# Decoder block on Trainium2: four of the sixteen state weighings of each scan visit move from GpSimd to VectorE, and the written-out order of steps is laid out anew

## The chip, the cores and the metric

The kernel runs on the eight cores of one Trainium2 chip. Each core takes one batch element (256 tokens of 256 channels), and the cores exchange nothing. The metric is device time in microseconds (us) of the slowest core, from the start of the program to its end. Engines are named as the profile names them: PE is TensorE (PEld its weight loads), DVE is VectorE, ACT is ScalarE, POOL is GpSimd, SP is the queue that issues the DMAs.

## The reference, cut to what matters

A decoder block: two Mamba layers, a masked cross attention with 16 heads, and a feed-forward part with ternary weights and int8-like activations. The change touches the scan of the Mamba layers:

```python
def mamba(x, in_w, cw, cb, xp_w, dtp_w, dtp_b, A_log, Dp, out_w):
    xc, z = jnp.split(jnp.einsum('bld,ed->ble', x, in_w), 2, axis=-1)
    xc = silu(causal_depthwise_conv(xc, cw) + cb)
    dt, Bm, Cm = jnp.split(jnp.einsum('ble,re->blr', xc, xp_w), [DT_RANK, DT_RANK + D_STATE], axis=-1)
    dt = jax.nn.softplus(jnp.einsum('blr,er->ble', dt, dtp_w) + dtp_b)
    dA = jnp.exp(dt[..., None] * -jnp.exp(A_log))
    dBu = (dt * xc)[..., None] * Bm[:, :, None, :]
    def step(h, inp):
        dA_t, dBu_t, C_t = inp
        h = dA_t * h + dBu_t
        return (h, jnp.einsum('ben,bn->be', h, C_t))
    y = scan(step) + xc * Dp
    return jnp.einsum('bld,de->ble', y * silu(z), out_w)
```

Here there are 512 inner channels and 16 states for each, so a token has 512 x 16 state values, each with its own decay, input and weight C.

## The kernel before

**Tiling.** A layer's 256 tokens are two tiles of 128. One tile in one layer is a visit; there are four (v = 0, 1 in layer 0, v = 2, 3 in layer 1). The scans of a visit are cut into 16 units, numbered by slots s = 0 to 15: a unit is two states of two chunks of 128 channels, 128 partitions by 512 numbers. For each unit four engines work in turn:

- ACT, `unit_decay` (L1061): four exponentials give the decays, into the SBUF tile `decay` for even slots and the PSUM tile `d_ps` for odd ones. Two of each kind exist.
- PE, `unit_input` (L720, with L727 for the carry), gives the input in PSUM (`u_ps`) for even slots. POOL, `unit_input` (L1564), gives it in SBUF (`u_sb`) for odd slots, from `dtx` and `b_rows`; in the second tile of a layer `add_carry` (L1576) adds what the first tile left, which `carry_over` (L1551) has worked out. One input of a scan is thus always in PSUM.
- DVE, `scan` (L1224): one tensor_tensor_scan writes the unit's slice of `state` in SBUF.
- POOL, `weigh` (L1586), multiplies the state by the rows of C (`c_rows`), both in SBUF, into one of three buffers `weighted` (RING = 3). It waits until the scan is done and the add three units back has freed the buffer.
- PE, `add_unit` (L738), sums it into the PSUM bank `y_ps` by four transposing matmuls.

When the sixteenth unit is added, DVE multiplies by silu(z) (`gate`, L1239), PE turns the product and projects it out, and DVE adds the residual (L1244). Ahead of its units a visit has its own preparation: layer norm, `project_x`, `convolve` (L645), `project_rows`, `project_z` (L661), `project_dt` (L684), `b_diagonals` on DVE (L1197), softplus on ACT (L1027), `scale_x` on DVE (L1205, `dtx` = dt times x, both in SBUF), `turn_dtx` (L693), and on SP the store of the B and C rows and their broadcast loads into `b_rows` and `c_rows`. It is interleaved with the units of the visit before. During visit 0 DVE also rounds the feed-forward weights to ternary (L1250 to L1270). During visit 3 the attention of the first tile begins (row maxima on DVE, L1333; layer norms L1283 to L1322). After visit 3 come the second attention tile and the feed-forward part.

**What sets the order.** Nothing schedules at run time. One list, `ORDER`, names all steps of all engines. Each engine walks through it and issues the steps that it has a function for, in that order, and waits on semaphores inside the steps. So an engine's queue is exactly the list cut down to its steps, and a step that waits holds up everything behind it on its engine. `weigh_done` counts weighed units; `y_added` counts added ones; `scanned` counts scans. The second visit's scan of a slot waits until the visit before has weighed that slot.

Of the kernel before, what the change touches and what calls it, by code (L numbers as in the profile page):

```python
# [11 lines left out]
ALU = mybir.AluOpType  # L12
# [5 lines left out]
P = 128  # L18
# [10 lines left out]
W = P  # L29
# [7 lines left out]
RING = 3  # L37
DECAYS = 2
# [51 lines left out]
    ("mean_weights",), ("project_values",), ("copy_x", 1, 0), ("quantise_weights", 0, 0), ("quantise_weights", 0, 1),  # L90
    ("skip", 0), ("copy_values",), ("unit_input", 0, 1), ("unit_decay", 0, 4), ("quantise_weights", 1, 0),
    ("convolve", 1, 0), ("copy_x", 1, 1), ("unit_input", 0, 3), ("unit_input", 0, 2), ("scan", 0, 1),
    ("convolve", 1, 1), ("quantise_weights", 1, 1), ("unit_input", 0, 5), ("unit_decay", 0, 5), ("silus", 1),
    ("scan", 0, 2), ("unit_input", 0, 4), ("scan", 0, 3), ("weigh", 0, 0), ("unit_input", 0, 6), ("scan", 0, 4),
    ("weigh", 0, 1), ("project_rows", 1), ("copy_rows", 1), ("scan", 0, 5), ("weigh", 0, 2), ("silu_z", 0),
    ("turn_rows", 1), ("project_dt", 1), ("b_diagonals", 1), ("unit_input", 0, 7), ("add_unit", 0, 0),
    ("add_unit", 0, 1), ("project_z", 1), ("quantise_weights", 0, 2), ("softplus", 1), ("first_exponents", 1),
    ("unit_input", 0, 9), ("quantise_weights", 1, 2), ("first_decays", 1), ("unit_input", 0, 8), ("negative_A", 1),
    ("carry_over", 1, 0), ("unit_decay", 0, 6), ("add_unit", 0, 2), ("weigh", 0, 3), ("scale_x", 1),
    ("unit_decay", 0, 7), ("unit_decay", 0, 8), ("weigh", 0, 4), ("add_unit", 0, 3), ("copy_z", 1), ("scan", 0, 6),  # L100
    ("unit_decay", 0, 9), ("weigh", 0, 5), ("add_unit", 0, 4), ("turn_dtx", 1), ("scan", 0, 7), ("unit_decay", 0, 10),
    ("weigh", 0, 6), ("add_unit", 0, 5), ("unit_input", 0, 10), ("scan", 0, 8), ("unit_decay", 0, 11),
    ("weigh", 0, 7), ("scan", 0, 9), ("unit_input", 0, 12), ("unit_decay", 0, 12), ("unit_input", 0, 11),
    ("add_unit", 0, 6), ("scan", 0, 10), ("unit_decay", 0, 13), ("add_unit", 0, 7), ("weigh", 0, 8), ("scan", 0, 11),
    ("unit_decay", 0, 14), ("unit_input", 0, 13), ("add_unit", 0, 8), ("scan", 0, 12), ("unit_decay", 0, 15),
    ("unit_input", 0, 14), ("unit_input", 0, 15), ("scan", 0, 13), ("unit_decay", 1, 0), ("weigh", 0, 9),
    ("scan", 0, 14), ("copy_dtxT", 1), ("unit_decay", 1, 1), ("unit_input", 1, 0), ("weigh", 0, 10), ("scan", 0, 15),
    ("unit_decay", 1, 2), ("add_unit", 0, 9), ("weigh", 0, 11), ("add_unit", 0, 10), ("unit_decay", 1, 3),
    ("weigh", 0, 12), ("add_unit", 0, 11), ("weigh", 0, 13), ("add_unit", 0, 12), ("weigh", 0, 14),
    ("add_unit", 0, 13), ("weigh", 0, 15), ("add_unit", 0, 14), ("unit_input", 1, 1), ("add_unit", 0, 15),  # L110
    ("gate", 0), ("unit_input", 1, 3), ("scan", 1, 0), ("turn_gated", 0), ("unit_input", 1, 2), ("copy_gated", 0),
    ("add_carry", 1, 1), ("add_carry", 1, 3), ("unit_decay", 1, 4), ("scan", 1, 1), ("carry_over", 1, 1),
    ("weigh", 1, 0), ("project_out", 0), ("scan", 1, 2), ("unit_decay", 1, 5), ("weigh", 1, 1), ("unit_decay", 1, 6),
    ("unit_input", 1, 4), ("add_out", 0), ("weigh", 1, 2), ("statistics", 2), ("skip", 1), ("root", 2),
    ("scan", 1, 3), ("add_unit", 1, 0), ("unit_input", 1, 5), ("normalise", 2), ("add_unit", 1, 1), ("scan", 1, 4),
    ("add_unit", 1, 2), ("unit_input", 1, 7), ("turn_x", 2), ("unit_input", 1, 6), ("copy_hT", 2),
    ("unit_decay", 1, 7), ("add_carry", 1, 5), ("carry_over", 1, 2), ("project_x", 2, 0), ("scan", 1, 5),
    ("carry_over", 1, 3), ("add_carry", 1, 7), ("unit_decay", 1, 8), ("weigh", 1, 3), ("project_x", 2, 1),
    ("scan", 1, 6), ("unit_decay", 1, 9), ("weigh", 1, 4), ("add_unit", 1, 3), ("scan", 1, 7), ("unit_input", 1, 8),
# [5 lines left out]
    ("project_rows", 2), ("weigh", 1, 8), ("unit_input", 1, 12), ("weigh", 1, 9), ("copy_rows", 2), ("turn_rows", 2),
    ("project_dt", 2), ("b_diagonals", 2), ("weigh", 1, 10), ("unit_input", 1, 14), ("softplus", 2),
    ("unit_input", 1, 15), ("scale_x", 2), ("add_unit", 1, 8), ("add_unit", 1, 9), ("unit_decay", 1, 13),
    ("add_carry", 1, 13), ("scan", 1, 12), ("turn_dtx", 2), ("add_carry", 1, 15), ("weigh", 1, 11),
    ("add_unit", 1, 10), ("unit_decay", 1, 14), ("project_z", 2), ("scan", 1, 13), ("weigh", 1, 12), ("copy_dtxT", 2),
    ("scan", 1, 14), ("unit_decay", 1, 15), ("weigh", 1, 13), ("add_unit", 1, 11), ("add_unit", 1, 12),  # L130
    ("unit_decay", 2, 0), ("scan", 1, 15), ("unit_input", 2, 0), ("weigh", 1, 14), ("unit_decay", 2, 1),
    ("add_unit", 1, 13), ("scan", 2, 0), ("weigh", 1, 15), ("add_unit", 1, 14), ("unit_decay", 2, 2), ("copy_z", 2),
    ("unit_input", 2, 1), ("add_unit", 1, 15), ("unit_decay", 2, 3), ("unit_input", 2, 2), ("gate", 1),
    ("unit_input", 2, 3), ("scan", 2, 1), ("turn_gated", 1), ("unit_input", 2, 4), ("copy_gated", 1), ("weigh", 2, 0),
# [81 lines left out]
def decoder_block(nc, ctx, d):  # L216
# [1472 lines left out]
```

## Time and profile before

| what | value |
|---|---|
| time, median of 2 runs (both) | 241.78 us (239.05 and 244.5) |
| the profiled execution's own time | 239.05 us |
| its span, slowest core (core 2) | 237.3 us |
| spans of the eight cores | 228.9 to 237.3 us |
| busy: PE, DVE, ACT, POOL | 184.4, 156.6, 154.2, 144.4 us |

The profile is one execution. The span runs from a core's first to its last instruction, and the execution's time has 1.75 us around it. A busy share is an average over stages with different limits; what a stage is worth is read from windows, timelines and waits of that stage. In a timeline row the first number is the start in us from the start of the span, the second how long it took; square brackets give the engine's idle time before it and what ended it. "x3" behind a row means three instructions merged in one row.

### The profile page before, as it was taken

The page shows a single profiled execution, that of the slowest core. Times are in us where ns is not written, and L with a number is a line of the kernel's source. Part 1 is how long each engine was busy: PE and PEld are TensorE (multiplying, and loading weights), DVE is VectorE, ACT ScalarE, POOL GpSimd, SP SyncE. Part 2 cuts the span into 40 slices and gives each one's busy share as a digit, 9 for nine tenths or more (in the row PEclk, how much of TensorE's full clock was granted, in tenths as well). Part 3 has the DMA queues.
Part 4 walks back from the last instruction along what each step waited for, and adds up shares of the span by engine and source line. Part 5 has one row for each costly group of instructions (what it writes and reads, how often), then busy time and mean ns, then how long its engine had stood idle before and what let it go on. Part 6 is the DMA issues. An engine that isn't in the chain of part 4 may idle for free.

```text
span 237.3 us, 3643 instructions; the slowest of 8 cores (228.9 to 237.3 us)
## 1 busy us (share of the span) xinstructions
PE 184.4 (78%) x1187; PEld 144.3 (61%) x1187; DVE 156.6 (66%) x244; ACT 154.2 (65%) x451; POOL 144.4 (61%) x167
## 2 busy tenths in 40 slices
PE   2996998696589998898997874999987684649270
PEld 0675896474369997677884763686756354429140
DVE  1109799979056756999555487777455856896635
ACT  2577858999344997988987880589563579603100
POOL 6800319899996999999999898869903000000002
PEclk9997999979959999999999999599999999555755
DMA  6995998480000001600003900000000000000001
GB/s 102 293 313 133 283 281 261 138 342 1 0 0 0 3 0 37 235 0 0 3 2 57 318 30 0 1 0 3 0 0 0 3 1 0 3 1 0 0 0 44
DMA packets 7462, 17.13 MB, mean 72 GB/s; under 512 B 866, under 2 KB 4850, under 8 KB 6804
## 3 DMA queue, kind: packets, MB, share of 16 engines
q1 hardware_dynamic: 7444, 16.91, 23.8%
q8 instruction: 9, 0.15, 0.3%
q14 instruction: 9, 0.07, 0.1%
HBM read 16.58 MB, written 0.33 MB: 71 GB/s over the span
## 4 chain that ended last, share of the span: by engine, by line
PE 41%; ACT 17%; DVE 13%; POOL 13%; issue 10%; DMA 4%; POOLq 0%; ACTq 0%; DVEq 0%
POOL weighted L1586 7%; PE u_ps L720 6%; PE y_ps L738 5%; PE bank L645 5%; ACT c_rows L1107 4%; ACT decay L1061 3%; DMA b_rows<-bc_rows_dram 3%; ACT d_ps L1061 2%; PE bank L631 2%; POOL u_sb L1564 2%; PE d_ps L909 2%; PE bank L670 2%; DVE state L1419 2%; PE bank L823 2%; PE y_ps L661 2%
## 5 line engine op out<-in xcount | busy, mean ns | idle before, releaser
L1586 POOL TENSOR_TENSOR weighted<-state,c_rows 128x512 f32<-128x512 f32 x64 | 80.2, 1279 | 5.6 <-DVE state L1224 3.1
L1564 POOL TENSOR_TENSOR u_sb<-dtx,b_rows 128x512 f32<-128x512 f32 x32 | 42.0, 1330 | 21.7 <-DMA b_rows<-bc_rows_dram 16.9
L738 PE MATMUL y_ps<-ident,weighted 128*128 128x128 f32 x256 | 38.3, 289 | 8.7 <-POOL weighted L1586 8.5
L1224 DVE TENSOR_TENSOR_SCAN state<-d_ps,u_sb 128x512 f32<-128x512 f32 x32 | 38.6, 1207 | 9.2 <-issue 3.3
L1224 DVE TENSOR_TENSOR_SCAN state<-decay,u_ps 128x512 f32<-128x512 f32 x32 | 38.5, 1203 | 6.6 <-PE u_ps L720 5.2
L1061 ACT ACTIVATE decay<-dt,negA 128x127 f32<-128x127 f32 x128 | 40.6, 392 | 1.3 <-DVE state L1224 1.3
L1061 ACT ACTIVATE d_ps<-dt,negA 128x127 f32<-128x127 f32 x128 | 39.4, 358 | 2.3 <-DVE state L1224 2.2
L1600 POOL TENSOR_TENSOR ln_rstd<-ln_var,minus_half 128x1 f32<-128x1 f32 x8 | 4.9, 618 | 57.2 <-DVE ln_var L1287 57.2
L738 PEld LDWEIGHTS y_ps<-ident,weighted 128*128 128x128 f32 x256 | 30.5, 148 | 14.0 <-POOL weighted L1586 12.2
L720 PE MATMUL u_ps<-b_diag,dtxT 128*128 128x256 f32 x128 | 35.7, 407 | 3.6 <-ACT dtxT L1041 1.8
L720 PEld LDWEIGHTS u_ps<-b_diag,dtxT 128*128 128x128 f32 x128 | 23.9, 204 | 8.1 <-DVE state L1224 2.9
L645 PE MATMUL bank<-conv_in,conv_diag 128*128 128x128 f32 x128 | 15.4, 276 | 0.4 <-ACT conv_in L991 0.4
L645 PEld LDWEIGHTS bank<-conv_in,conv_diag 128*128 128x128 f32 x128 | 14.8, 192 | 0.7 <-issue 0.6
L1107 ACT ACTIVATE c_rows<-bank,negmax 128x256 f32<-128x256 f32 x20 | 9.2, 474 | 4.3 <-DVE negmax L1333 4.3
L1239 DVE TENSOR_TENSOR gated<-y_ps,zs 128x512 f32<-128x512 f32 x4 | 2.8, 691 | 13.5 <-PE y_ps L738 13.5
L1197 DVE TENSOR_TENSOR b_diag<-ident,bank 128x1024 f32<-128x1024 f32 x4 | 4.8, 1207 | 9.6 <-PE bank L677 9.6
L1333 DVE TENSOR_REDUCE negmax<-bank 128x2 f32<-128x512 f32 x10 | 6.4, 683 | 6.4 <-PE bank L826 6.4
L631 PEld LDWEIGHTS bank<-hT,w_in 128*128 128x128 f32 x64 | 8.6, 209 | 1.1 <-ACT hT L984 0.7
L631 PE MATMUL bank<-hT,w_in 128*128 128x128 f32 x64 | 8.8, 293 | 0.3 <-ACT hT L984 0.2
L661 PE MATMUL y_ps<-w_mix,hT 128*128 128x512 f32 x16 | 7.6, 600 | 0.0
L835 PE MATMUL bank<-ident,c_rows 128*128 128x128 f32 x40 | 6.2, 283 | 1.4 <-ACT c_rows L1107 1.2
L727 PEld LDWEIGHTS u_ps<-carry,ident 128*128 128x128 f32 x32 | 6.3, 199 | 1.6 <-POOL carry L1551 0.7
(214 smaller groups left out, 333.8 us busy)
## 6 DMA issues: line engine op xcount, KB each, us to landing
c_rows<-bc_rows_dram SPq DMA_DIRECT2D x4, 1024.0 KB, 8.0
state<-in_ffn_w SPq DMA_DIRECT2D x2, 1024.0 KB, 12.7
b_rows<-bc_rows_dram SPq DMA_DIRECT2D x4, 512.0 KB, 5.1
w_mix<-in_w_mix SPq DMA_DIRECT2D x2, 674.0 KB
w_out<-in_w_out SPq DMA_DIRECT2D x2, 512.0 KB, 12.4
conv_diag<-in_tap_diag SPq DMA_DIRECT2D x1, 1024.0 KB, 8.4
conv_diag<-in_ffn_diag SPq DMA_DIRECT2D x1, 768.0 KB, 10.8
w_in<-in_w_in SPq DMA_DIRECT2D x1, 522.0 KB, 10.0
```

Of the source, the lines that this page charges most:

```text
L631: mm = pe.matmul(half_bank(half)[:, e % 2 * W:(e % 2 + 1) * W], w_in[layer(v)][:, k * E + e * P:k * E + (e + 1) * P], hT[:, k, :], start=( ...
L645: mm = pe.matmul(half_bank(half)[:, e % 2 * W:(e % 2 + 1) * W], conv_diag[:, e * CONV + c, :], conv_in[layer(v)][:, e, tile(v) * W + c:til ...
L661: mm = pe.matmul(y_ps[v % 2][:, :], hT[:, k, :], w_mix[layer(v)][:, W_Z + k * E:W_Z + (k + 1) * E], start=(k == 0), stop=(k == KD - 1))
L720: mm = pe.matmul(u_ps[g % 2][:, e * 2 * W:(e + 1) * 2 * W], dtxT[v % 2][:, (chunk(s) + e) * P:(chunk(s) + e + 1) * P], b_diag[v % 2][:, 2 ...
L727: mm = pe.matmul(u_ps[g % 2][:, :].rearrange("p (c l) -> p c l", l=W)[:, :, 0], ident[:, :], carry[:, pair(s), chunk(s):chunk(s) + 2, :].r ...
L738: mm = pe.matmul(y_ps[v % 2][:, (chunk(s) + e) * P:(chunk(s) + e + 1) * P], weighted[g % RING][:, e, n, :], ident[:, :], start=False, stop ...
L1061: a = nc.scalar.activation((decay if on_pe(s) else d_ps)[g // 2 % DECAYS][:, e, n, 1:], dt[v % 2][:, chunk(s) + e, 1:], ACT.Exp, scale=neg ...
L1107: a = nc.scalar.activation(probs[i % AHEAD][:, h, :], pair_bank(t, u)[:, h * L:(h + 1) * L], ACT.Exp, bias=negmax[i % AHEAD][:, h:h + 1], ...
L1224: nc.vector.tensor_tensor_scan(state[:, slot(s), :, :].rearrange("p c l -> p (c l)"), (decay if on_pe(s) else d_ps)[g // 2 % DECAYS][:, :, ...
L1333: nc.vector.tensor_reduce(negmax[i % AHEAD][:, :], pair_bank(t, u)[:, :].rearrange("p (h l) -> p h l", h=2), AX.X, ALU.max, negate=True).t ...
L1564: nc.gpsimd.tensor_tensor(u_sb[g % 2][:, :, :, :], dtx[v % 2][:, chunk(s):chunk(s) + 2, :].unsqueeze(2).to_broadcast([P, 2, 2, W]), b_rows ...
L1586: nc.gpsimd.tensor_tensor(weighted[g % RING][:, :, :, :], state[:, slot(s), :, :].rearrange("p (e n) l -> p e n l", e=2), c_rows[v % 2][:, ...
```

## The change

A tuple `WEIGHED_BY_DVE = (9, 11, 13, 15)` names four slots. DVE gets a `weigh` of its own for them, the same multiplication with the same operands; POOL's skips them. A second semaphore, `dve_weigh_done`, counts DVE's. All waits on weighed units are split: `add_unit` waits on the engine's semaphore that weighs its slot, SP waits on both before it loads `c_rows` anew, and a scan of a slot that DVE weighs no longer waits for the weighing in the visit before, as that comes earlier on the same engine. The ring of three `weighted` buffers is still shared and goes by slot number. The list `ORDER` is replaced by a new one.

```diff
+WEIGHED_BY_DVE = (9, 11, 13, 15)
...
-    ("unit_input", 0, 14), ("unit_input", 0, 15), ("scan", 0, 13), ("unit_decay", 1, 0), ("weigh", 0, 9),
...
+    ("unit_input", 0, 15), ("unit_decay", 1, 1), ("add_unit", 0, 7), ("weigh", 0, 9), ("add_unit", 0, 8),
...
+    def dve_weighs(g):
+
+        return g // UNITS_N * len(WEIGHED_BY_DVE) + sum(s < g % UNITS_N for s in WEIGHED_BY_DVE)
+
+    def pool_weighs(g):
+
+        return g - dve_weighs(g)
+
...
-                after(sp, weigh_done, UNITS_N * (v - 1))
+                after(sp, weigh_done, pool_weighs(max(0, UNITS_N * (v - 1))))
+                after(sp, dve_weigh_done, dve_weighs(max(0, UNITS_N * (v - 1))))
...
-                pe.wait_ge(weigh_done, g + 1)
+                if s in WEIGHED_BY_DVE:
+                    pe.wait_ge(dve_weigh_done, dve_weighs(g) + 1)
+                else:
+                    pe.wait_ge(weigh_done, pool_weighs(g) + 1)
...
-                after(ve, weigh_done, g - UNITS_N + 1)
+                if v and s not in WEIGHED_BY_DVE:
+                    ve.wait_ge(weigh_done, pool_weighs(g - UNITS_N) + 1)
...
+            def weigh(v, s):
+
+                if s not in WEIGHED_BY_DVE:
+                    return
+                g = UNITS_N * v + s
+                if s == WEIGHED_BY_DVE[0]:
+                    ve.wait_ge(c_rows_loaded, 16 * v + 16)
+                after(ve, y_added, g - RING + 1)
+                ve.wait_ge(scanned, g + 1)
+                nc.vector.tensor_tensor(weighted[g % RING][:, :, :, :],
+                                        state[:, slot(s), :, :].rearrange("p (e n) l -> p e n l", e=2),
+                                        c_rows[v % 2][:, 2 * pair(s):2 * pair(s) + 2, :].unsqueeze(1).to_broadcast([P, 2, 2, W]),
+                                        ALU.mult).then_inc(dve_weigh_done, 1)
+
...
             def weigh(v, s):
 
+                if s in WEIGHED_BY_DVE:
+                    return
                 g = UNITS_N * v + s
```

On POOL, the end of visit 0 before. The number behind `weighted` is the ring buffer, `dtx0` belongs to visit 0 and `dtx1` to visit 1; the seven weighings in a row are slots 9 to 15:

```order
L1564 TENSOR_TENSOR u_sb1<-dtx0,b_rows0 128x512
L1586 TENSOR_TENSOR weighted0<-state,c_rows0 128x512
L1586 TENSOR_TENSOR weighted1<-state,c_rows0 128x512
L1586 TENSOR_TENSOR weighted2<-state,c_rows0 128x512
L1586 TENSOR_TENSOR weighted0<-state,c_rows0 128x512
L1586 TENSOR_TENSOR weighted1<-state,c_rows0 128x512
L1586 TENSOR_TENSOR weighted2<-state,c_rows0 128x512
L1586 TENSOR_TENSOR weighted0<-state,c_rows0 128x512
L1564 TENSOR_TENSOR u_sb0<-dtx1,b_rows1 128x512
```

The same place on POOL in the changed kernel, where the weighings behind the last input of visit 0 are slots 10, 12 and 14:

```order
L1619 TENSOR_TENSOR weighted2<-state,c_rows0 128x512
L1595 TENSOR_TENSOR u_sb1<-dtx0,b_rows0 128x512
L1619 TENSOR_TENSOR weighted1<-state,c_rows0 128x512
L1619 TENSOR_TENSOR weighted0<-state,c_rows0 128x512
L1619 TENSOR_TENSOR weighted2<-state,c_rows0 128x512
L1595 TENSOR_TENSOR u_sb0<-dtx1,b_rows1 128x512
```

Four weighings are gone from POOL's queue between the last input of visit 0 and the first of visit 1.

On DVE, the end of visit 0 before: the last three scans (slots 13 to 15), the gate of visit 0, the first scan of visit 1:

```order
L1224 SCALAR_TENSOR_TENSOR state<-d_ps0,u_sb0 128x512
L1224 SCALAR_TENSOR_TENSOR state<-decay1,u_ps1 128x512
L1224 SCALAR_TENSOR_TENSOR state<-d_ps1,u_sb1 128x512
L1239 TENSOR_TENSOR gated<-y_ps0,zs0 128x512
L1224 SCALAR_TENSOR_TENSOR state<-decay0,u_ps0 128x512
```

The same place on DVE in the changed kernel, where L1254 is the new weighing (slots 9, 11, 13, 15) and L1263 copies z of visit 1 out of PSUM:

```order
L1241 SCALAR_TENSOR_TENSOR state<-d_ps0,u_sb0 128x512
L1241 SCALAR_TENSOR_TENSOR state<-decay1,u_ps1 128x512
L1254 TENSOR_TENSOR weighted0<-state,c_rows0 128x512
L1254 TENSOR_TENSOR weighted2<-state,c_rows0 128x512
L1241 SCALAR_TENSOR_TENSOR state<-d_ps1,u_sb1 128x512
L1254 TENSOR_TENSOR weighted1<-state,c_rows0 128x512
L1254 TENSOR_TENSOR weighted0<-state,c_rows0 128x512
L1263 COPY zs1<-y_ps1 128x512
L1270 TENSOR_TENSOR gated<-y_ps0,zs0 128x512
L1241 SCALAR_TENSOR_TENSOR state<-decay0,u_ps0 128x512
```

Four weighings stand between the fifteenth scan and the gate, and the copy of z comes from ahead of the seventh scan to behind them.

On PE, the preparation of visit 0 before, from the convolution on (L670 is `project_rows`, L677 `turn_rows`):

```order
L645 MATMUL bank<-conv_in,conv_diag 128x128 x16
L670 MATMUL bank<-xc,w_mix 64x128 x4
L661 MATMUL y_ps<-w_mix,hT 128x512 x2
L677 MATMUL bank<-ident,low_rows 128x16
L684 MATMUL bank<-low_rows,dtw 128x128 x4
```

And in the changed kernel:

```order
L658 MATMUL bank<-conv_in,conv_diag 128x128 x16
L683 MATMUL bank<-xc,w_mix 64x128 x4
L690 MATMUL bank<-ident,low_rows 128x16
L697 MATMUL bank<-low_rows,dtw 128x128 x4
L674 MATMUL y_ps<-w_mix,hT 128x512 x2
```

The projection of z now follows that of dt.

## Rows read from the trace of the kernel before

**Rows 1.** Page of the profile: span, busy time of two engines
```profile
span 237.3 us, 3643 instructions; the slowest of 8 cores (228.9 to 237.3 us)
...
PE 184.4 (78%) x1187; PEld 144.3 (61%) x1187; DVE 156.6 (66%) x244; ACT 154.2 (65%) x451; POOL 144.4 (61%) x167
```

**Rows 2.** Spans of the cores, mean granted TensorE clock
```profile
core 1: 231.2 us, clock 0.923
core 2: 237.3 us, clock 0.890
```

**Rows 3.** Groups by line on POOL: count, busy us and mean ns, idle before
```profile
L1586 POOL TENSOR_TENSOR weighted<-state,c_rows 128x512 f32<-128x512 f32 x64 | 80.2, 1279 | 5.6 <-DVE state L1224 3.1 <-PE y_ps L738 2.3
L1564 POOL TENSOR_TENSOR u_sb<-dtx,b_rows 128x512 f32<-128x512 f32 x32 | 42.0, 1330 | 21.7 <-DMA b_rows<-bc_rows_dram 16.9 <-DVE state L1224 4.8
```

**Rows 4.** Windows of the slowest core, cut where the visits end
```profile
core 2: us, PE busy (x) PEld busy (x) DVE busy (x) ACT busy (x) POOL busy (x), PEclk, DMA share, GB/s
41.00:67.00 26.00, 17.84 (x94) 13.45 (x92) 16.92 (x16) 19.98 (x63) 25.35 (x22) 0.91 0.31 114
67.00:101.00 34.00, 31.88 (x204) 27.82 (x205) 25.22 (x26) 27.39 (x79) 31.39 (x37) 0.92 0.15 48
101.00:133.00 32.00, 28.59 (x193) 23.82 (x192) 21.26 (x24) 27.58 (x80) 30.81 (x29) 1.00 0.13 27
133.00:172.00 39.00, 33.04 (x215) 25.77 (x213) 28.59 (x36) 26.25 (x90) 34.79 (x40) 0.91 0.10 41
```

**Rows 5.** Timeline of POOL: start, length, line, count
```profile
56.80 8.64 POOL L1586 TENSOR_TENSOR weighted<-state,c_rows 128x512 f32<-128x512 f32 x7
...
88.72 3.73 POOL L1586 TENSOR_TENSOR weighted<-state,c_rows 128x512 f32<-128x512 f32 x3
...
126.11 4.33 POOL L1586 TENSOR_TENSOR weighted<-state,c_rows 128x512 f32<-128x512 f32 x3
```

**Rows 6.** Timeline of DVE: start, length, line, idle before and releaser
```profile
18.84 0.69 DVE L1205 TENSOR_TENSOR dtx<-dt,xc 128x512 f32<-128x512 f32 x1 [0.34 <-ACT dt L1027]
...
43.95 1.76 DVE L1205 TENSOR_TENSOR dtx<-dt,xc 128x512 f32<-128x512 f32 x1
...
66.64 0.69 DVE L1239 TENSOR_TENSOR gated<-y_ps,zs 128x512 f32<-128x512 f32 x1 [7.45 <-PE y_ps L738]
...
92.06 2.17 DVE L1205 TENSOR_TENSOR dtx<-dt,xc 128x512 f32<-128x512 f32 x1 [0.27 <-ACT dt L1027]
...
101.33 0.69 DVE L1239 TENSOR_TENSOR gated<-y_ps,zs 128x512 f32<-128x512 f32 x1 [0.53 <-PE y_ps L738]
...
128.49 0.83 DVE L1205 TENSOR_TENSOR dtx<-dt,xc 128x512 f32<-128x512 f32 x1
132.68 0.69 DVE L1239 TENSOR_TENSOR gated<-y_ps,zs 128x512 f32<-128x512 f32 x1 [3.36 <-PE y_ps L738]
...
144.89 2.58 DVE L1322 TENSOR_TENSOR rstd_keep<-ln_rstd,keep 128x1 f32<-128x1 f32 x1 [1.18 <-POOL ln_rstd L1600]
...
171.80 0.69 DVE L1239 TENSOR_TENSOR gated<-y_ps,zs 128x512 f32<-128x512 f32 x1 [2.14 <-PE y_ps L738]
...
180.79 0.16 DVE L1322 TENSOR_TENSOR rstd_keep<-ln_rstd,keep 128x1 f32<-128x1 f32 x1 [0.66 <-POOL ln_rstd L1600]
```

**Rows 7.** Timeline of DVE on core 1, ends of the first two visits
```profile
66.94 0.69 DVE L1239 TENSOR_TENSOR gated<-y_ps,zs 128x512 f32<-128x512 f32 x1 [7.08 <-PE y_ps L738]
...
99.42 0.69 DVE L1239 TENSOR_TENSOR gated<-y_ps,zs 128x512 f32<-128x512 f32 x1 [0.53 <-PE y_ps L738]
```

**Rows 8.** Windows of TensorE, slowest core, then core 1
```profile
68.00:72.00 4.00, 4.00 (x13) 0.50 0.00 0
...
68.00:72.00 4.00, 4.00 (x24) 1.00 0.00 0
```

**Rows 9.** Timeline of PE, start of visit 0
```profile
15.11 1.98 PE L661 MATMUL y_ps<-w_mix,hT 128*128 128x512 f32 x4
...
17.02 1.16 PE L684 MATMUL bank<-low_rows,dtw 17*128 17x128 f32 x8
```

More of the change, by code:

```diff
@@ L90 @@
[L90 to L104, printed above, removed]
@@ L110 @@
[L110 to L119, printed above, removed]
@@ L125 @@
[L125 to L134, printed above, removed]
@@ new lines @@
+    ("weigh", 1, 8), ("add_unit", 1, 7), ("copy_rows", 2), ("weigh", 1, 9), ("turn_rows", 2), ("project_dt", 2),
+    ("unit_input", 1, 13), ("unit_input", 1, 12), ("softplus", 2), ("b_diagonals", 2), ("unit_input", 1, 14),
+    ("scale_x", 2), ("add_carry", 1, 13), ("weigh", 1, 10), ("unit_decay", 1, 13), ("scan", 1, 12),
+    ("add_unit", 1, 8), ("add_unit", 1, 9), ("unit_decay", 1, 14), ("weigh", 1, 11), ("turn_dtx", 2),
+    ("unit_input", 1, 15), ("add_unit", 1, 10), ("scan", 1, 13), ("add_unit", 1, 11), ("copy_dtxT", 2),
@@ new lines @@
+    ("weigh", 2, 13), ("project_dt", 3), ("weigh", 2, 14), ("b_diagonals", 3), ("add_unit", 2, 12),
+    ("add_unit", 2, 13), ("softplus", 3), ("scale_x", 3), ("first_exponents", 3), ("weigh", 2, 15), ("turn_dtx", 3),
+    ("first_decays", 3), ("add_unit", 2, 14), ("copy_dtxT", 3), ("carry_over", 3, 0), ("add_unit", 2, 15),
+    ("offset_x", 0), ("unit_decay", 3, 0), ("unit_input", 3, 0), ("gate", 2), ("unit_input", 3, 1),
+    ("unit_decay", 3, 1), ("unit_input", 3, 2), ("scan", 3, 0), ("add_carry", 3, 1), ("unit_decay", 3, 2),
@@ new lines @@
+    ("scores", 0, 2), ("weigh", 3, 12), ("weigh", 3, 13), ("offset_x", 1), ("add_unit", 3, 11), ("scan", 3, 15),
+    ("add_unit", 3, 12), ("weigh", 3, 14), ("weigh_values", 0, 0), ("maximum", 0, 4), ("maximum", 0, 5),
+    ("add_bias", 0), ("exps", 0, 4), ("add_unit", 3, 13), ("weigh", 3, 15), ("add_unit", 3, 14), ("exps", 0, 5),
+    ("turn_probs", 0, 4), ("add_unit", 3, 15), ("copy_probs", 0, 4), ("turn_probs", 0, 5), ("gate", 3),
+    ("copy_probs", 0, 5), ("turn_gated", 3), ("scores", 0, 3), ("copy_gated", 3), ("project_out", 3),
@@ L1481, in _ @@
                                     ALU.add).then_inc(parity_ready, 1)
-            parts = {"statistics": statistics, "b_diagonals": b_diagonals, "scale_x": scale_x, "scan": scan, "copy_z": copy_z, "gate": gate, "add_out": add_out,
+            parts = {"statistics": statistics, "b_diagonals": b_diagonals, "scale_x": scale_x, "scan": scan, "weigh": weigh, "copy_z": copy_z, "gate": gate, "add_out": add_out,
                      "sum_weights": sum_weights, "mean_weights": mean_weights, "quantise_weights": quantise_weights,
```

197 lines of the change are left out of this document (110 added, 87 removed).

## The prediction

> **What bounds the kernel now.** I read the page first, then the spans of the cores, then the groups by line, windows cut at the ends of the visits, and last the timelines there. On the page no engine is full: POOL, the one that is relieved, is busy 144.4 of 237.3 us, the least of the four [rows 1]. That average is of no use, since most of POOL's work lies between 41 and 172 us. Cut by visit it reads otherwise: POOL is busy 25.35 of 26, 31.39 of 34, 30.81 of 32 and 34.79 of 39 us [rows 4]. Through the first three visits POOL is the bound, with PE close behind (31.88 of 34, 28.59 of 32), and DVE has room: it is busy 25.22 of 34 and 21.26 of 32 us. The reader is to see in the groups what fills POOL: 64 weighings at 1279 ns and 32 inputs at 1330 ns, with only 5.6 us of idle time ahead of all the weighings [rows 3]. The gates, where a visit's sum is complete, lie at 66.64, 101.33, 132.68 and 171.80 us; ahead of the first DVE stood idle 7.45 us, waiting for adds that waited for POOL's last seven weighings, 8.64 us in a row [rows 5, 6].
>
> The slowest core also lost time to its clock: from 68 to 72 us it was granted 0.50 (the 1.2 GHz level) where core 1 had 1.00 (2.4 GHz) [rows 8], right after the stretch in which PE waited for each weighing. Core 1 passed visit 1 in 99.42 - 66.94 = 32.5 us, the slowest core in 34.7 us, and core 1's span is 6.1 us shorter at a clock of 0.923 against 0.890 [rows 2, 6, 7].
>
> **POOL's saving.** Sixteen weighings leave POOL, four in each visit. Seven in a row took 8.64 us, so a weighing is worth 1.23 us of POOL's time [rows 5]: 4.9 us a visit, 19.7 us in all. Not all of it is free, as follows.
>
> **DVE's cost.** The trace of before has no weighing on DVE. The nearest row is `dtx`, also a product of two 128x512 fp32 tiles in SBUF. It took 0.69 us at 18.84 us, while POOL was idle, but 1.76, 2.17 and 0.83 us in the other three visits, where POOL worked [rows 6]. So it waits for POOL. And POOL waits for it: three weighings beside the `dtx` of 128.49 us took 4.33 us where three others took 3.73 [rows 5], 0.60 us more, which is about that product's own length. The lower bound is thus 0.69 us for a weighing on DVE; the mean of the three busy ones is 1.59 us, which I take; 2.17 us is the longest of them. The upper bound is the tiny product at 144.89 us: 2.58 us for a 128x1 operation that took 0.16 us at 180.79 us, so 2.42 us of waiting, two of POOL's operations [rows 6]. With 0.69 us of own work that makes 3.1 us. POOL's give-back is 0 to 0.60 us for each weighing; I take 0.55, 2.2 us a visit. POOL's net saving is 4.9 - 2.2 = 2.7 us a visit, DVE's new load 4 x 1.59 = 6.4 us.
>
> The Trainium skill (SBUF — State Buffer, "Who interferes with whom") says that a VectorE instruction with two SBUF inputs and a GpSimd one that reads SBUF exclude each other for a whole instruction, and that who issues first has it. The rows agree on the exclusion, not on the turn: 2.58 us is longer than the rest of one POOL operation. By the rule alone a DVE weighing would wait half of a 1.23 us operation on average, 0.69 + 0.62 = 1.31 us, and the sum below would be about 1 us lower.
>
> **Visit by visit, on the slowest core.**
> - Start. Moving the projection of z (1.98 us on PE) behind that of dt lets dt start when its rows are there, about 1 us before 17.02 us [rows 9]. The projection then stands before `turn_dtx`, which gives some of it back, and DVE's rounding of weights follows at its own pace. I take 0.5 us off; 0 to 1.
> - Visit 0. POOL's last weighing ended at 56.80 + 8.64 = 65.44 us [rows 5]; less 4.9, plus 2.2 is 62.7, and the gate 1.2 us later as before, at 63.9. DVE: its scans ended 7.45 us ahead of 66.64, at 59.2. The four weighings add 6.4 us; the moved copy costs nothing, as it only changes place. So DVE is done at 65.6. The later one counts: 1.0 us off; with 0.69 us each the POOL end decides, 2.7 off. I take 1.5.
> - Visit 1. POOL could be 2.7 us faster. DVE would be busy 25.2 + 6.4 = 31.6 us [rows 4] of 34.7 - 2.7 = 32.0: nearly full, and it cannot be full, as its scans wait for inputs and decays. Behind a waiting DVE weighing stand the next scan, hence PE's and POOL's next inputs (each needs the scan of the second unit of its kind back), ACT's decays, and POOL's own weighing two slots on (it needs the add of DVE's). I take 1.5 us off.
> - Visit 2. DVE 21.3 + 6.4 = 27.7 us, no bound. POOL alone would allow 31.4 - 2.7 = 28.7 us, where PE's 28.6 us [rows 4] stand against it. I take 1.0 us off.
> - Visit 3. POOL is busy 34.8 of 39 us, so it bounds only parts; DVE gets 28.6 + 6.4 = 35.0 us with the attention's maxima. I take 1.0 us off.
> - After visit 3 the work is the same, in nearly the same order: 0.
>
> Splitting semaphores adds waits on PE and SP only where one stood before; SP's two waits ask for weighings two visits back, long done: 0.
>
> The sum is 0.5 + 1.5 + 1.5 + 1.0 + 1.0 = 5.5 us. From the profiled execution's own time of 239.05 us that gives 233.5 us. That execution is the faster of two; their median is 241.78, so against the median it would be 8.3 us less. All shares below are against 239.05.
>
> **The rivals.**
> - *DVE loses its turn.* Where POOL has its next operation ready at once, DVE waits for two, as at 144.89 us. Each weighing then costs 3.1 us, a visit 12.4. DVE would need 25.2 + 12.4 = 37.6, 21.3 + 12.4 = 33.7 and 28.6 + 12.4 = 41.0 us against visits of 34.7, 31.4 and 39.1: 2.9, 2.3 and 1.9 us late, and the first gate comes at 59.2 + 12.4 = 71.6, 5 us late. Sum 12.1 us slower: 251. It decides from the wait at which visit 1 is full: (34.7 - 25.2) / 4 = 2.4 us a weighing, 1.7 of it waiting. For it: two of the four waits read are over or near that (2.42 and 2.17 - 0.69 = 1.48). Against it: the other two are 1.07 and 0.14, and POOL with four operations fewer has gaps.
> - *Another engine takes over.* POOL is relieved, but PE and the chain of scans keep the visits 1 to 3 as long as they are, and only the start and visit 0 gain: 239.05 - 2.0 = 237. For it: PE busy 31.88 of 34. Against it: part of that is matmuls that are stretched by half clock.
> - *The clock comes back too.* Adds then come from two engines in turn at the end of visit 0, PE idles less there, and the slowest core passes visit 1 like core 1: 34.7 - 32.5 = 2.2 us more off, and as much again in visit 3, where it also lost to core 1: 229. For it: core 1 shows it possible. Against it: some core of eight is likely to be caught somewhere.
> - The change may not do what it says if POOL's next weighing stands waiting for DVE's through the ring of three; that ends in one of the first two.
>
> **How the numbers follow.** Chances: forecast 0.40 (its own spread 231 to 236), another engine 0.26, the clock 0.16, DVE loses its turn 0.18 in degrees from 240 to 251. The range goes to 227 below, where the clock and the lower bound of DVE's cost come together, and to 243 above, which takes in the milder half of the lost turns. About 2 per cent, or 4.8 us, is what can be told from no change: below 234.3 lie some six tenths of the forecast, all of the clock's and a little of the second rival, 0.24 + 0.16 + 0.05 = 0.45; above 243.8 some six tenths of the lost turns and a little for a core that falls to half clock more often, 0.11 + 0.04 = 0.15; within them 0.40.
>
> **What would show it.** In the profile after: 48 weighings on POOL near 1.3 us; 16 on DVE with a mean near 1.6 us and a spread from 0.7 to 2.2; gates at about 64.6, 97.8, 128.2 and 166.3 us; DVE's idle time ahead of the first gate gone; POOL busy some 30 us a visit. The prediction is wrong in its largest term if DVE's weighings average over 2.4 us, if visit 1 is not under 34 us, or if POOL shows new idle time whose releaser is an add of a slot that DVE weighed.

## The result, and the profile after

The changed kernel takes 233.19 us (median of 13 runs, 230.78 to 239.78) against 241.45 us of the kernel before (12 runs): a ratio of 0.968 with a 95% interval of 0.964 to 0.973. Every ratio here compares undisturbed executions alone, because in some executions of either kernel part of the cores run at a granted clock near 0.80 and the time is some per cent longer. The profiled execution after took 230.78 us with a span of 229.0 us, 8.3 us less than the one shown of before. Timed once more, the ratio was 0.965 (0.959 to 0.972).

The page of the changed kernel, span and busy times, then three groups by line (L1619 is POOL's weighing, L1254 DVE's, L1595 POOL's input):

```profile
span 229.0 us, 3645 instructions; the slowest of 8 cores (225.2 to 229.0 us)
...
PE 180.9 (79%) x1187; PEld 141.6 (62%) x1187; DVE 169.9 (74%) x260; ACT 154.4 (67%) x451; POOL 129.5 (57%) x151
...
L1619 POOL TENSOR_TENSOR weighted<-state,c_rows 128x512 f32<-128x512 f32 x48 | 61.3, 1296 | 5.6 <-PE y_ps L754 3.6
L1595 POOL TENSOR_TENSOR u_sb<-dtx,b_rows 128x512 f32<-128x512 f32 x32 | 44.6, 1402 | 24.0 <-DMA b_rows<-bc_rows_dram 19.5
...
L1254 DVE TENSOR_TENSOR weighted<-state,c_rows 128x512 f32<-128x512 f32 x16 | 16.8, 1047 | 4.3 <-PE y_ps L754 3.2
```

POOL has lost sixteen weighings and 14.9 us of busy time against [rows 1], DVE has gained 13.3 us. DVE's weighing took 1.05 us in the mean here, 1.08 us over the eight cores. POOL's own are hardly longer: 1296 against 1279 ns, and its inputs 1402 against 1330 ns [rows 3], 3.1 us for all 80.

The windows of the slowest core after, cut at its gates (66.37, 99.14, 128.45 and 163.21 us):

```profile
core 1: us, PE busy (x) PEld busy (x) DVE busy (x) ACT busy (x) POOL busy (x), PEclk, DMA share, GB/s
66.40:99.20 32.80, 29.54 (x203) 25.70 (x203) 27.67 (x30) 28.67 (x84) 29.24 (x35) 1.00 0.16 50
99.20:128.50 29.30, 27.12 (x184) 22.93 (x185) 25.18 (x30) 25.13 (x71) 26.72 (x25) 1.00 0.09 18
128.50:163.20 34.70, 30.14 (x198) 23.37 (x198) 32.08 (x39) 27.66 (x95) 30.86 (x36) 1.00 0.15 56
```

The same windows of the kernel before on core 1, one of those that kept the full clock there (gates at 66.94, 99.42, 130.86 and 166.29 us):

```profile
core 1: us, PE busy (x) PEld busy (x) DVE busy (x) ACT busy (x) POOL busy (x), PEclk, DMA share, GB/s
67.00:99.40 32.40, 29.90 (x206) 26.24 (x207) 25.53 (x26) 27.76 (x80) 32.32 (x38) 1.00 0.18 50
99.40:130.90 31.50, 28.03 (x189) 23.26 (x189) 20.98 (x24) 27.15 (x78) 31.02 (x29) 1.00 0.19 57
130.90:166.30 35.40, 31.32 (x214) 24.00 (x213) 28.06 (x36) 26.78 (x91) 33.73 (x40) 1.00 0.07 18
```

The reader is to see two things. POOL was busy 32.32 of 32.4 us in visit 1 before and is busy 29.24 of 32.8 us now, and the visit is no shorter: 3.6 us of time that POOL is not busy bought nothing there. In visit 2 it bought 2.1 us. Second, these rows have a granted clock of 1.00 throughout, and the slowest core before had 0.92 and 0.91 in visits 1 and 3 [rows 4]. By part, from the gates:

| us | to gate 0 | visit 1 | visit 2 | visit 3 | rest |
|---|---|---|---|---|---|
| before, slowest core | 66.6 | 34.7 | 31.4 | 39.1 | 65.5 |
| before, core 1 | 66.9 | 32.5 | 31.4 | 35.4 | 64.9 |
| after, slowest core | 66.4 | 32.8 | 29.3 | 34.8 | 65.8 |
| before, all cores | mean 67.3 | 32.5 to 34.7 | 31.3 to 31.4 | 35.3 to 39.1 | 64.8 to 65.5 |
| after, all cores | mean 64.9 | 32.8 | 29.3 | 34.4 to 36.7 | 64.2 to 66.6 |

DVE's timeline after, weighings and gates of the first three visits:

```profile
59.20 0.67 DVE L1254 TENSOR_TENSOR weighted<-state,c_rows 128x512 f32<-128x512 f32 x1
60.61 1.43 DVE L1254 TENSOR_TENSOR weighted<-state,c_rows 128x512 f32<-128x512 f32 x1 [0.75 <-PE y_ps L754]
...
63.09 0.85 DVE L1254 TENSOR_TENSOR weighted<-state,c_rows 128x512 f32<-128x512 f32 x1
64.15 1.47 DVE L1254 TENSOR_TENSOR weighted<-state,c_rows 128x512 f32<-128x512 f32 x1 [0.20 <-PE y_ps L754]
...
66.37 0.69 DVE L1270 TENSOR_TENSOR gated<-y_ps,zs 128x512 f32<-128x512 f32 x1
...
86.86 1.36 DVE L1254 TENSOR_TENSOR weighted<-state,c_rows 128x512 f32<-128x512 f32 x1 [0.66 <-issue]
...
94.30 0.69 DVE L1254 TENSOR_TENSOR weighted<-state,c_rows 128x512 f32<-128x512 f32 x1
...
117.19 1.82 DVE L1254 TENSOR_TENSOR weighted<-state,c_rows 128x512 f32<-128x512 f32 x1
...
123.92 0.69 DVE L1254 TENSOR_TENSOR weighted<-state,c_rows 128x512 f32<-128x512 f32 x1 [1.94 <-PE y_ps L754]
```

The 7.45 us that DVE stood idle ahead of the first gate [rows 6] are gone. Nine of the sixteen take 0.66 to 0.85 us, the product and hardly a wait; the others are up to 1.2 us longer than the shortest. POOL shows a little new idle time: ahead of its weighings it waited 3.6 us for adds, against 2.3 us in the slowest core before, and some of it stands ahead of slots 12 and 14, whose buffer is freed by the add of a unit that DVE weighed (0.64 us in visit 0, 1.30 us in visit 2).

### The profile page after: what moved, and what is told of

Read it like the earlier page. It is cut to its first block, busy times and chain, and to the rows that moved or that the text cites. A ratio compares the mean times of both kernels' runs of the same rounds, so it can differ in the third digit from the quotient of the medians.

```text
span 229.0 us, 3645 instructions; the slowest of 8 cores (225.2 to 229.0 us)
## 1 busy us (share of the span) xinstructions
PE 180.9 (79%) x1187; PEld 141.6 (62%) x1187; DVE 169.9 (74%) x260; ACT 154.4 (67%) x451; POOL 129.5 (57%) x151
## 4 chain that ended last, share of the span: by engine, by line
ACT 25%; PE 22%; POOL 18%; DVE 12%; issue 12%; DMA 7%; SPq 1%; POOLq 0%; ACTq 0%; DVEq 0%
POOL weighted L1619 10%; ACT d_ps L1077 5%; POOL u_sb L1595 5%; DMA dtw<-in_dtw 4%; ACT decay L1077 4%; ACT c_rows L1123 4%; DVE state L1241 3%; DMA b_rows<-bc_rows_dram 3%; ACT L1013 2%; PE d_ps L925 2%; PE y_ps L674 2%; DVE state L1450 2%; PE u_ps L955 2%; ACT xc L1016 2%; PE y_ps L754 2%
## 5 line engine op out<-in xcount | busy, mean ns | idle before, releaser
L1619 POOL TENSOR_TENSOR weighted<-state,c_rows 128x512 f32<-128x512 f32 x48 | 61.3, 1296 | 5.6 <-PE y_ps L754 3.6
L1595 POOL TENSOR_TENSOR u_sb<-dtx,b_rows 128x512 f32<-128x512 f32 x32 | 44.6, 1402 | 24.0 <-DMA b_rows<-bc_rows_dram 19.5
L754 PE MATMUL y_ps<-ident,weighted 128*128 128x128 f32 x256 | 36.5, 279 | 3.6 <-POOL weighted L1619 2.9
L733 PE MATMUL u_ps<-b_diag,dtxT 128*128 128x256 f32 x128 | 35.3, 405 | 3.1 <-DVE state L1241 1.9
L754 PEld LDWEIGHTS y_ps<-ident,weighted 128*128 128x128 f32 x256 | 29.2, 143 | 8.4 <-POOL weighted L1619 5.3
L1254 DVE TENSOR_TENSOR weighted<-state,c_rows 128x512 f32<-128x512 f32 x16 | 16.8, 1047 | 4.3 <-PE y_ps L754 3.2
L644 PEld LDWEIGHTS bank<-hT,w_in 128*128 128x128 f32 x64 | 9.2, 223 | 1.2 <-ACT hT L1000 0.6
L644 PE MATMUL bank<-hT,w_in 128*128 128x128 f32 x64 | 9.4, 306 | 0.2 <-ACT hT L1000 0.2
L674 PE MATMUL y_ps<-w_mix,hT 128*128 128x512 f32 x16 | 8.4, 650 | 0.0
L778 PE MATMUL bank<-w_out,gT 128*128 128x256 f32 x24 | 5.9, 388 | 2.0 <-ACT gT L1084 2.0
## 6 DMA issues: line engine op xcount, KB each, us to landing
w_out<-in_w_out SPq DMA_DIRECT2D x2, 512.0 KB, 14.9
```

The source lines that it names most:

```text
L644: mm = pe.matmul(half_bank(half)[:, e % 2 * W:(e % 2 + 1) * W], w_in[layer(v)][:, k * E + e * P:k * E + (e + 1) * P], hT[:, k, :], start=( ...
L674: mm = pe.matmul(y_ps[v % 2][:, :], hT[:, k, :], w_mix[layer(v)][:, W_Z + k * E:W_Z + (k + 1) * E], start=(k == 0), stop=(k == KD - 1))
L733: mm = pe.matmul(u_ps[g % 2][:, e * 2 * W:(e + 1) * 2 * W], dtxT[v % 2][:, (chunk(s) + e) * P:(chunk(s) + e + 1) * P], b_diag[v % 2][:, 2 ...
L754: mm = pe.matmul(y_ps[v % 2][:, (chunk(s) + e) * P:(chunk(s) + e + 1) * P], weighted[g % RING][:, e, n, :], ident[:, :], start=False, stop ...
L1254: nc.vector.tensor_tensor(weighted[g % RING][:, :, :, :], state[:, slot(s), :, :].rearrange("p (e n) l -> p e n l", e=2), c_rows[v % 2][:, ...
L1595: nc.gpsimd.tensor_tensor(u_sb[g % 2][:, :, :, :], dtx[v % 2][:, chunk(s):chunk(s) + 2, :].unsqueeze(2).to_broadcast([P, 2, 2, W]), b_rows ...
```

## The experiments

**Which half of the change pays.** The list alone, with all weighings on POOL. Where the new list has a weighing ahead of that of a lower slot, the two stand in order of slots here:

```diff
-WEIGHED_BY_DVE = (9, 11, 13, 15)
+WEIGHED_BY_DVE = ()
```

> The new order of steps with all sixteen weighings of a visit on POOL (where two weighings stood swapped in the list, they stand in order of slots). If moving the weighings to VectorE is what pays, this is as slow as before or slower: POOL has its 1.23 us a weighing back, 240 us, ratio 1.00 or above, and the weighings of slots 9 to 15 end visit 0 with VectorE idle before the gate again. If the new order alone pays, the ratio is near the changed kernel's 0.97.

Measured: 245.09 us (median of 4), ratio 1.015 (0.996 to 1.034). Visit 1 took 34.0 us or more, visit 2 32.2 to 33.3 us, visit 3 36.8 to 38.3 us, and DVE again stood idle ahead of the first gate (8.0 us on core 2). The new order alone gains nothing; the interval does not exclude that it is no slower than before.

The move alone, with the old list (the changed kernel's code, `ORDER` of before):

> The old order of steps with the four weighings of a visit on VectorE, each at the place where the list had it for POOL. If the move of the weighings pays whatever the order, ratio near 0.97 to 0.98. If the new order is needed, because a weighing on VectorE that is queued early holds up the scans behind it, ratio 0.99 or above and new idle time of VectorE ahead of its weighings, ended by adds on PE.

Measured: 242.18 us, ratio 0.995 (0.986 to 1.005). The move alone gives next to nothing, as the second expectation had it, but not by the waits that it named: DVE stood idle only 1.4 us for adds ahead of its weighings (core 0). Visit 2 fell to 30.0 us on seven cores, but visit 1 took 34.0 us on all, 1.5 more than on a core that kept its clock before. The DVE timeline in visit 1, and POOL's at the same time, on core 7:

```profile
86.73 1.22 DVE L1239 TENSOR_TENSOR_SCAN state<-d_ps,u_sb 128x512 f32<-128x512 f32 x1 [0.27 <-POOL u_sb L1605]
87.87 4.27 DVE L1252 TENSOR_TENSOR weighted<-state,c_rows 128x512 f32<-128x512 f32 x1
92.06 1.21 DVE L1211 TENSOR_TENSOR b_diag<-ident,bank 128x1024 f32<-128x1024 f32 x1
```

```profile
87.86 2.49 POOL L1617 TENSOR_TENSOR weighted<-state,c_rows 128x512 f32<-128x512 f32 x2
90.31 1.27 POOL L1593 TENSOR_TENSOR u_sb<-dtx,b_rows 128x512 f32<-128x512 f32 x1
91.54 0.81 POOL L1605 TENSOR_TENSOR u_sb<-u_sb,carry 128x4 f32<-128x4 f32 x2
...
95.15 1.56 POOL L1617 TENSOR_TENSOR weighted<-state,c_rows 128x512 f32<-128x512 f32 x1 [2.80 <-PE y_ps L752]
```

DVE asked at 87.87 us, and three POOL operations went ahead of it, two of which began after it had asked. It had its turn at about 91.5 us. That is the first rival of the prediction, with 3.6 us of waiting in place of 2.4. The last row is its fourth rival, the ring of three: POOL's weighing of slot 12 waits 2.80 us for the add of slot 9, the unit that DVE weighed late. Over the whole run POOL waited 7.0 to 12.7 us for adds ahead of its weighings, against 0.2 to 2.3 us before and 3.5 to 4.0 us in the changed kernel. To see whether the lost turn is on the path, that one weighing was replaced by a copy with one SBUF input (arguments shortened):

```diff
+                if g == UNITS_N + 9:
+                    nc.vector.tensor_reduce(weighted[...], state[...].unsqueeze(2), AX.X, ALU.add).then_inc(dve_weigh_done, 1)
+                    return
```

> The old order with the weighings on VectorE, but that of slot 9 in visit 1 replaced by a copy with one input in SBUF (the product with C is left out for that slot). With the product it took 4.27 us there on every core, of which 3.6 us is waiting while POOL's operations went ahead one after another, and visit 1 took 34.0 us. Theory: that lost turn is on the path. Then the copy takes 0.68 us and visit 1 falls by 1.5 us or more, below 32.5. Rival: the old order makes visit 1 slow in another way; then the copy is short and visit 1 stays above 33.5 us.

Measured: the copy took 0.66 us and visit 1 32.36 to 32.47 us on the eight cores, against 33.94 to 34.05, and in place of POOL's wait of 2.80 us stands one of 1.07 us for a scan. The lost turn cost 1.55 us. In the new order the weighing of slot 9 in visit 1 took 1.36 us.

The four kernels side by side, each stage on the core that was shortest in it, which leaves the clock out as far as it can be:

| us | second scan to gate 0 | visit 1 | visit 2 | visit 3 | sum |
|---|---|---|---|---|---|
| before | 32.8 | 32.5 | 31.3 | 35.3 | 131.9 |
| new list alone | 32.9 | 34.0 | 32.2 | 36.8 | 135.9 |
| move alone | 31.5 | 33.9 | 30.0 | 36.1 | 131.5 |
| both | 30.6 | 32.8 | 29.3 | 34.4 | 127.1 |

The new list costs 4 us as long as POOL weighs all units, and is worth as much once DVE weighs four. Why it costs time alone was not looked into. The clock adds to this: with the move alone, visit 3 took 36.1 us on two cores and 37.8 to 41.1 us on the six whose granted clock fell there, and the slowest core sets the time.

**What exclusion still costs the changed kernel.** All sixteen weighings of DVE as copies (arguments shortened):

```diff
-                nc.vector.tensor_tensor(weighted[g % RING][:, :, :, :], state[...], c_rows[...], ALU.mult)
+                nc.vector.tensor_reduce(weighted[...], state[...].unsqueeze(2), AX.X, ALU.add)
```

> The changed kernel with VectorE's weighing replaced by a reduction over an axis of one element, which copies the state into the weighted buffer: one input in SBUF, and the product with the rows of C is left out for slots 9, 11, 13 and 15. If exclusion between VectorE and POOL still costs, VectorE's sixteen take 0.68 us each in place of 1.05 (5.9 us less in all), POOL's operations beside them fall back to 1.25 us, and the time falls by 1 to 3 us (ratio 0.955 to 0.965). If other chains set the pace, the operations are shorter all the same and the time stays within 0.5 us of the changed kernel.

Measured: 230.81 us, ratio 0.957 (0.943 to 0.971), an interval that overlaps the changed kernel's, so the stages have to tell. The copies took 0.69 us (median), and POOL's 80 operations 2.5 us less in all (mean of the cores). Visit 1 is 32.2 us (0.5 less), visit 2 29.0 (0.3 less), visit 3 34.1 to 34.6 (34.4 to 36.7 in the changed kernel); from the second scan to the first gate 30.0 to 30.3 us on seven cores against 30.6. So of DVE's 5.9 us, some 1.5 us are on the path.

**What sets visit 1.** Half of the exponentials of slots 4 to 11 of visit 1 left out, in the changed kernel and in the one before:

```diff
-                    for n in range(2):
+                    for n in range(1 if v == 1 and 4 <= s < 12 else 2):
```

> The changed kernel without half of the exponentials of slots 4 to 11 of visit 1 (16 of 64 instructions of 0.3 us step; those decays are left as they were). Theory: once POOL is relieved, ACT's chain of decays sets visit 1 in the changed kernel, so visit 1 falls from 32.8 us by 1.5 to 3.5 us, down to what POOL and PE need (29 to 31 us). Rival: the exclusion between VectorE and POOL, or PE, sets it; then visit 1 stays within 0.5 us of 32.8.

> The kernel before with the same half of visit 1's exponentials left out. Theory: POOL sets visit 1 before the change (busy 32.3 of 32.4 us on an undisturbed core), so visit 1 stays at 32.5 us within 0.5 us. Rival: ACT set it before too; then it falls by 1.5 us or more.

Measured after: visit 1 took 30.7 us on all eight cores, 2.1 less. Measured before: 32.48 us on the one core (core 3) that had the full clock throughout the visit, against 32.5 us, so no gain; the seven others, whose clock was low at its start, took 33.7 to 34.3. Windows of the first kernel (core 1), then of the second (core 3):

```profile
62.90:93.60 30.70, 28.97 (x203) 25.67 (x203) 26.78 (x29) 23.67 (x65) 29.90 (x35) 1.00 0.17 53
```

```profile
68.00:101.00 33.00, 30.40 (x210) 26.52 (x209) 25.89 (x27) 23.88 (x65) 32.92 (x38) 1.00 0.19 49
```

Before, POOL is busy 32.92 of 33 us with ACT at 23.88: POOL sets the visit. With ACT relieved in the changed kernel, POOL is full again, 29.90 of 30.7 us. Where ACT stood in the way shows in the last 24 us of the visit on core 1, in the kernel before and then in the changed one:

```profile
75.00:99.40 24.40, 22.68 (x160) 19.53 (x159) 17.95 (x15) 22.92 (x66) 24.40 (x27) 1.00 0.24 67
```

```profile
74.90:99.20 24.30, 22.50 (x159) 19.32 (x157) 19.77 (x19) 22.94 (x67) 20.96 (x22) 1.00 0.22 67
```

POOL was full there (24.40 us) and is not now (20.96), and ACT, which had 22.92 us before, has 22.94 of 24.3: the same work in the same time. PE is nearly as busy (22.50 us), but the time fell when exponentials alone were left out.

**The start.** The projection of z of visit 0 moved behind that of dt, in the kernel before:

> The kernel before with one step moved, the projection of z of visit 0 behind that of dt. Prediction's term for the start: dt's matmuls about 1 us earlier, of which 0.5 us reach the first gate. Against it: the loads of b_rows land between 27 and 30 us whatever PE does and VectorE's rounding of weights sets the pace up to 36 us; then the mean over the cores of the first gate (67.3 us before) moves by less than the spread of the cores, 2 us, and what can be read is only where the first scans and the rounding start relative to the landing of the first load.

Inconclusive for the time. The mean first gate was 66.5 us against 67.3, but the kernel with visit 1's exponentials halved, which is that of before up to there, had 66.8. The second scan, which stands ahead of the last step of the first rounding of weights, began at 34.24 us in the mean of the cores before and at 34.16 us in the changed kernel.

**The clock.** Two fillers behind each of the last seven adds of visit 0, in the kernel before:

```diff
                 mm.then_inc(y_added, 1)
+                if v == 0 and s >= 9:
+                    pe.wait_ge(z_copied, 2)
+                    keep_clock(y_ps[1], 2)
```

> The kernel before, with two bf16 matmuls of 128x512 into the idle bank y_ps1 behind each of the last seven adds of visit 0, where PE waits 0.57 us for each weighing. Theory: a part of what the change gave on the slowest core is that no core falls to half clock around 65 us. Then here no core shows a granted clock under 1.00 from 64 to 76 us, visit 1 takes 32.5 us on all cores (34.7, 34.1 and 33.7 us on three of them before), and the time is 1 to 2 us below that of before (ratio 0.992 to 0.996). Rival: the clock of these cores has no part in it; then visit 1 keeps its spread over the cores and the ratio is 1.00.

> The kernel before with the fourteen fillers at the end of visit 0 once more, timed in more rounds, as its first timing gave no ratio. The first look showed visit 1 at 32.5 us on all eight cores. Theory: that clock loss is a part of the change's gain on the slowest core: ratio 0.985 to 0.996, visit 1 again 32.5 us on all cores. Rival: other cores lose their clock later (visit 3, where three cores took 38 us), and the slowest of eight is as slow as before: ratio 0.997 to 1.005.

Measured: at first 241.94 us (median of 4), which settles nothing; the second time 238.59 us, ratio 0.982 (0.974 to 0.991), a little more than expected. Visit 1 took 32.5 us on all eight cores in the first profile, with a granted clock of 1.00 from 64 to 76 us on each; in the second 32.3 to 32.6 us on six cores and 35.7 us on two whose mean granted clock was near 0.80. Where the slowest core before was granted 0.50 [rows 8], a row of core 1 there reads:

```profile
68.00:72.00 4.00, 3.56 (x22) 1.00 0.00 0
```

So with no work taken from POOL, fillers alone gave 1.8 per cent where the change gave 3.2, with wide intervals. That doesn't make it a part of fixed size in the change, as each moves waits about.

**A version that beats both.** The changed kernel still runs at half clock for most of its last 35 us (0.55 in the mean of core 1 from 194 to 229 us). There 50 fillers went into the idle bank `u_ps[0]`:

```diff
+                    filled = {("turn_probs", 1, 7): 3, ("turn_recip", 1): 3, ("weigh_values", 1, 1): 6, ("project_o", 1): 4,
+                              ("turn_largest", 0): 6, ("scale_rows", 0): 4, ("turn_tokens", 1): 3, ("tap", 1): 10,
+                              ("turn_largest", 1): 6, ("scale_rows", 1): 5}.get((what, *where), 0)
+                    if filled:
+                        pe.wait_ge(pT_copied, PAIRS + 6)
+                        keep_clock(u_ps[0], filled)
```

> The changed kernel with bf16 matmuls of 128x512 into the idle bank u_ps0, three to ten of them (50 in all), at ten places of the last 40 us, where PE waits and the granted clock is 0.50. Theory: those matmuls keep the clock at 1.00, so the convolution on PE there (5.0 us) takes 2.5 to 3 us and the last projection (3.6 us) some 2 us, 3 to 6 us off in all: ratio to before 0.945 to 0.957. Rival: the fillers stand in the way of what they wait for, or the clock stays at 0.50 all the same; then the ratio is 0.97 or above.

Measured: 229.18 us (median of 6) against 242.99 of before on the same chip, without an interval. The last part took 61.5 to 62.9 us on all cores (64.2 to 66.6 after the change). PE's windows in the changed kernel (core 1), then in this one (core 2):

```profile
200.00:206.00 6.00, 3.01 (x18) 0.50 0.00 0
206.00:212.00 6.00, 5.67 (x31) 0.57 0.00 0
```

```profile
200.00:206.00 6.00, 4.12 (x19) 1.00 0.00 0
206.00:212.00 6.00, 5.37 (x48) 1.00 0.01 3
```

The convolution on PE went from 5.01 to 2.92 us, the last projection from 3.60 to 2.11 us. With eight more fillers in the first part of visit 3, beside the changed kernel on one chip:

> The changed kernel once more, beside the two versions with a kept clock and on their chip: ratio 0.96 to 0.975 as before, visits 1 and 2 at 32.8 and 29.3 us, the last part (gate of visit 3 to the end) 64 to 67 us.

> The changed kernel with the fillers of the last 40 us and eight more in the first part of visit 3 (bank y_ps0, two behind the first add, six behind the input of slot 6), where some cores fell to half clock. Theory: the slowest core is then one that no longer loses its clock at 138 to 146 us, visit 3 is 34.4 to 35 us on all cores (34.4 to 36.7 in the changed kernel), the last part is 61.5 to 63 us, ratio 0.94 to 0.95. Rival: fillers delay scores and adds of visit 3; then visit 3 is longer than 35 us on all cores.

Measured: the changed kernel 232.02 us, ratio 0.965 (0.959 to 0.972); the version with fillers 228.03 us, ratio 0.948 (0.942 to 0.954). Visit 3 took 34.4 to 34.6 us on seven cores and 35.9 on one, which had the full clock there, so what held that one up is open.

The profile of the changed kernel in that run holds one more thing. Its slowest core was core 4, with 232.7 us against 224.5 to 231.0. DVE's weighing of slot 9 in visit 2 on core 4, then on core 3:

```profile
116.63 4.28 DVE L1254 TENSOR_TENSOR weighted<-state,c_rows 128x512 f32<-128x512 f32 x1
...
126.98 0.69 DVE L1254 TENSOR_TENSOR weighted<-state,c_rows 128x512 f32<-128x512 f32 x1 [3.25 <-PE y_ps L754]
```

```profile
116.38 1.82 DVE L1254 TENSOR_TENSOR weighted<-state,c_rows 128x512 f32<-128x512 f32 x1
```

One core lost turns that the seven others won, in the same instructions, and its visit 2 took 32.9 us in place of 29.3; its clock fell to 0.72 from 120 to 126 us. In the version with 50 fillers the same weighing took 4.30 and 4.27 us on two cores, and these passed visit 2 in 32.9 us too.

## Why the prediction came out right, and where its steps did not

The forecast was 233.5 us and the measured median is 233.19. That the two numbers lie so close is in part luck. The forecast took 5.5 us off 239.05, the fastest of what became twelve runs of the kernel before with a median of 241.45; the measured gain is 7.7 us by the ratio and 8.3 us from profile to profile. A start that was too low and a gain that was too small offset each other. The sum of 5.5 us is near what a core gains that kept its clock before: 2.4 us in the mean to the first gate, -0.3, 2.1 and 0.7 us in the three visits, 4.9 in all (core 1 for the visits). The slowest core gained more, as before it had lost clock as well. The direction and the bound, POOL, were right; the steps behind the sum were partly wrong, and their errors offset each other too:

- *DVE's cost, 1.59 us a weighing.* It was 1.05, below the 1.31 us of half an operation's wait as well. The mean of three products beside a full POOL was too high a price for a kernel in which POOL has gaps. The Trainium skill (SBUF — State Buffer, "Who interferes with whom") has it that whoever issues first gets the shared ports for the whole instruction; the weighings of 4.27 and 4.28 us above do not agree, as POOL operations that began later went first. The same section of the Trainium skill says that a DVE instruction with at most one SBUF input, outside DVE's two-port modes, does not contend with GpSimd; the copies, at 0.69 us, agree.
- *POOL's give-back, 0.55 us each, 8.8 in all.* 2.5 us by the kernel with copies, 3.1 us against the kernel before.
- *Start, 0.5 us.* The second scan began 0.1 us earlier. What the moved projection gives was not to be told from the spread of the loads.
- *Visit 0, 1.5 us.* From the second scan to the gate it went from 32.8 to 33.3 us down to 30.6 (31.5 on one core): 2.2 to 2.7 us off, near the value at which the POOL end was to decide.
- *Visit 1, 1.5 us.* The step that failed. The slowest core shows 1.9 us off, but by its clock; a core that kept its clock shows 0.3 us more. The prediction had PE and the chain of scans as the ones to take over and DVE as nearly full; DVE is busy 27.7 of 32.8 us. It is mostly ACT: with half of some decays left out the visit falls by 2.1 us, with DVE's waits taken out by 0.5. ACT's row [rows 4] had 27.39 of 34 us, and the prediction didn't read it.
- *Visit 2, 1.0 us.* It was 2.1. PE's busy time of 28.6 us was taken for a floor. It came from a window 0.65 us longer than the visit, and PE is busy 27.1 of 29.3 us now; what made up the rest of the difference is not shown.
- *Visit 3, 1.0 us.* 0.7 us on core 1 of both kernels, 4.4 from slowest core to slowest core, where the clock had been 0.91 and is 1.00.
- *The clock, counted at nothing and given 0.16.* The rival's mechanism came true beside the forecast: no core now has a long visit 1, and the 230.78 us of the profiled execution are nearer the rival's 229 than the forecast. Fillers in the kernel before show that the clock explains the spread of that visit; for visit 3 the rows of before and after alone speak for it.
- *DVE loses its turn, 0.18.* It is real, but not everywhere: once on each core in the old order (1.55 us), and on one core of eight in one profile of the changed kernel (3.6 us).
- *The ring of three, said to end in one of the first two rivals.* In the old order it did, with POOL's 2.80 us behind the lost turn. Of the prediction's signs of being wrong one showed, in a small way: POOL waits 3.6 us for adds, in part for units that DVE weighed.

That the order matters was no term of the sum beyond the start. Neither half of the change gains by itself (1.015 and 0.995), and together they gain 3 per cent.

## What to carry to other kernels

When an engine is relieved, read the busy share of every other engine in that stage, not of the two that take part alone: here a third one, ACT, kept visit 1 as long as it was. An operation moved to an engine that can be held up by the relieved one is to be priced by where it stands in the queue: the same move in a list that was not laid out for it lost one turn of 3.6 us and gave nothing in all. And look at each core's clock in each stage before explaining the slowest core's time by its instructions: a gain there may be the clock's, and a few idle matmuls may buy it more cheaply.

## What the runs showed of the hardware

- A DVE product of two SBUF tiles waited 3.6 us behind three POOL operations, two of which began after it had asked. With the old list all eight cores show this (4.26 to 4.31 us); in the changed kernel the same instruction took 1.81 to 1.84 us on seven cores and 4.28 us on one of the same execution, and no run here shows what decides it.
- DVE copies with one SBUF input beside a busy POOL took 0.68 us in the mean of the eight cores, where the products of two SBUF tiles at the same places took 1.08 us.
- In the last 35 us of the changed kernel PE was busy 17.4 us and the granted clock 0.55 in the mean (core 1). With fillers of 0.23 to 0.27 us each in PE's waits it was 1.00 from 192 to 216 us on all eight cores.
